# Four threshold counts of a tile in one step, threshold moves split between ScalarE and GpSimd, output three steps closer

**Profile.** The page is one execution under the profiler, slowest core; times in us unless marked ns, Lnnn a source line. Parts: engine busy times, 40 slices in busy tenths (PEclk is TensorE's granted clock), DMA queues, the critical chain, the costliest instruction groups (busy, mean ns, idle before and its releaser), DMA issues.

```text
span 694.2 us, 8155 instructions
## 1 busy us (share of the span) xinstructions
PE 589.0 (85%) x2374; PEld 256.9 (37%) x2374; DVE 537.7 (77%) x646; ACT 525.3 (76%) x659; POOL 349.2 (50%) x721
## 2 busy tenths in 40 slices
PE   0578896999999999999999999999999988055573
PEld 0233342444444444444444444444444433022221
DVE  4671856688888888888888888888888898677751
ACT  3436477679989988998888998998998988864322
POOL 0202731246556556556556556556556566565631
PEclk9877897999999999999999999999999999577786
DMA  9931121446464546464445554546444453233351
GB/s 343 389 100 47 22 55 36 85 77 112 101 122 91 123 69 143 70 134 87 110 89 121 91 122 91 123 91 122 92 91 93 91 92 76 45 77 76 78 104 46
DMA packets 184480, 71.61 MB, mean 103 GB/s; under 512 B 168048, under 2 KB 176240, under 8 KB 183792
## 3 DMA queue, kind: packets, MB, share of 16 engines
q1 hardware_dynamic: 184432, 71.07, 46.5%
HBM read 20.72 MB, written 8.39 MB: 42 GB/s over the span
## 4 chain that ended last, share of the span: by engine, by line
PE 28%; POOL 19%; issue 18%; DVE 6%; DMA 3%; ACT 1%; DVEq 0%; POOLq 0%; ACTq 0%
PE z_ps L805 8%; PE o_ps L821 8%; PE o_ps L815 8%; POOL nmean L328 4%; PE u_ps L791 4%; POOL rs L337 3%; DMA hT<-hh 3%; POOL x1b L345 2%; POOL b L340 2%; DVE m L650 2%; POOL x1g L349 1%; DVE w_sb L645 1%; DVE z_sb L703 1%; DVE hh L639 1%; ACT hh L504 1%
## 5 line engine op out<-in xcount | busy, mean ns | idle before, releaser
L480 ACT ACTIVATE junk<-z_sb,t_col 128x2048 f16<-128x2048 f32 x128 | 254.8, 1992 | 41.1 <-POOL t_col L383 41.1
L805 PE MATMUL z_ps<-t_syn,xhT 128*128 128x512 f16 x1024 | 226.2, 379 | 0.6 <-issue 0.6
L791 PE MATMUL u_ps<-weff,xT_sb 128*128 128x512 f32 x256 | 132.8, 667 | 32.8 <-DVE weff L578 16.8
L805 PEld LDWEIGHTS z_ps<-t_syn,xhT 128*128 128x128 f16 x1024 | 100.0, 98 | 131.8 <-issue 18.5
L345 POOL TENSOR_TENSOR x1b<-x1s,vecs 128x512 f32<-128x512 f32 x32 | 42.8, 1339 | 198.7 <-DVE z_sb L703 198.6
L815 PE MATMUL o_ps<-t_out,hT 128*128 128x512 f16 x512 | 123.6, 397 | 6.7 <-DMA hT<-hh 6.7
L821 PE MATMUL o_ps<-t_out,hT 128*128 128x512 f16 x512 | 117.4, 383 | 3.4 <-DMA hT<-hh 3.4
L669 DVE SCALAR_TENSOR_TENSOR z_sb<-z_ps,sc,bias_z 128x1024 f32<-128x1024 f32 x64 | 81.6, 1278 | 49.6 <-PE z_ps L805 49.6
L703 DVE SCALAR_TENSOR_TENSOR z_sb<-z_sb,thr 128x2048 f32<-128x2048 f32 x32 | 75.3, 2352 | 31.8 <-issue 16.3
L639 DVE TENSOR_TENSOR hh<-z_sb,hh 128x2048 f16<-128x2048 f32 x32 | 84.5, 2639 | 3.2 <-ACT hh L504 3.2
L791 PEld LDWEIGHTS u_ps<-weff,xT_sb 128*128 128x128 f32 x256 | 51.5, 212 | 89.6 <-issue 88.6
(11 more groups left out here) (114 smaller groups left out, 514.4 us busy)
## 6 DMA issues: line engine op xcount, KB each, us to landing
xT_sb<-in_xT SPq DMA_DIRECT2D x16, 512.0 KB, 4.8
out_y<-y_sb SPq DMA_DIRECT2D x32, 256.0 KB, 2.3
z_sb<-in_w_synT SPq DMA_DIRECT2D x4, 1024.0 KB, 13.0
z_sb<-in_w_outT SPq DMA_DIRECT2D x2, 1024.0 KB, 18.7
hh<-in_w_outT SPq DMA_DIRECT2D x2, 1024.0 KB, 13.7
weff<-in_wT SPq DMA_DIRECT2D x1, 1024.0 KB, 5.5
w_sb<-in_dwT SPq DMA_DIRECT2D x1, 1024.0 KB, 7.7
bias_z<-in_b_syn SPq DMA_DIRECT2D x1, 1024.0 KB, 17.4
```

Source lines behind the costliest of these rows:

```text
L480: a_.activation(junk[:, done[0] % 2, :], z_sb[:, t % ZS, :], ACT.Sign, bias=bias, scale=-1.0, accum_out=signs[:, t % CS:t % CS + 1]).then_ ...
L791: last = mm(u_ps[:, :], xT_sb[:, j, k, (t % 2) * P:(t % 2 + 1) * P], weff[:, k, :], start=k == 0, stop=k == KD - 1)
L805: last = mm(z_ps[:, c, b * BANK:(b + 1) * BANK], xhT[:, j, h * KD + k, :], t_syn[:, k, n0:n0 + BANK], start=k == 0 and h == 0, stop=k == K ...
```

**Starting point.**

- median time: 695.01 us
- profiled execution: 695.96 us, span 694.2 us
- busy share PE / DVE / ACT / POOL: 85% / 77% / 76% / 50%
- PE busy in 300 to 400 us: 99.49 us
- PE busy in 600 to 650 us: 24.76 us, at a granted clock of 0.73
- mask `below` (L645), mean: 2345 ns
- `top8` (L650), mean: 2294 ns
- evacuation of one half (L669), mean: 1278 ns
- GpSimd `nmean` (L328), mean: 2091 ns

**Computes.**

```python
def reference(x, W, target_W, delta_W, W_syn, b_syn, W_out, b_out, gamma, beta):
    # x: 8 x 512 x 512 tokens (4096 x 512), W_syn: 2048 x 512, W_out: 512 x 2048
    x = _layernorm(x + einsum('bsi,oi->bso', x, W + delta_W))
    z = x @ ternary_quant(W_syn).T + b_syn            # 4096 x 2048
    k = int(2048 * (1.0 - 0.9))                       # 204
    thresh = top_k(z, k)[:, -1:]
    hidden = where(z >= thresh, relu(z), 0.0)
    out = hidden @ ternary_quant(W_out).T + b_out
    f = layernorm(x + out, gamma, beta)
    return _layernorm(x + f)
# ternary_quant(W): clip(round(W / mean|W|), -1, 1) * mean|W|
```

**Patch.** The counts 0, 1, 2 and 3 of a tile are all made in the tile's own step, and count 4 in the next. The moves after counts 0 and 1 are one small ScalarE instruction each; those after counts 2 and 3 are GpSimd's. The old gate on small deviations and the old lower bound on the threshold go from the first moves. Selection comes in step t+2, the output product in t+3, second norm and output in t+4. The negated means of the second and third norm are two GpSimd instructions with semaphores of their own. The fill is written out by hand: ScalarE makes one side of the ternary synapse weights with Sign, VectorE takes over one of the four sums of absolute output weights and the scaling of the vectors. The starting constant SPREAD goes from 1.2965 to 1.295.

```diff
-L_SEL, L_MM3, L_LN2, L_OUT = 4, 5, 6, 7
-A_LN1, A_MM1 = 2, 3
+L_SEL, L_MM3, L_LN2, L_OUT = 2, 3, 4, 4
+A_X, A_LN1, A_MM1 = 1, 3, 3
...
+            def first_step(t):
+
+                act.wait_ge(counted, count_no(t, 0))
+                a_.activation(t_col[:, t % 2, 1:2], signs[:, t % 2, 0:1], ACT.Identity,
+                              bias=start[:, 3:4], scale=start[:, 2:3]).then_inc(t_first, 1)
+
+            def second_step(t):
+
+                act.wait_ge(counted, count_no(t, 1))
+                act.wait_ge(base_made, t + 1)
+                a_.activation(t_col[:, t % 2, 2:3], signs[:, t % 2, 1:2], ACT.Identity,
+                              bias=base[:, t % 2:t % 2 + 1], scale=start[:, 2:3]).then_inc(t_second, 1)
...
+            for s in range(1, LAST + 1):
+                l, e, a = s - L_MM3, s - L_OUT, s + A_LN1
+                if live(s):
+                    count(s, 0)
+                if live(s):
+                    first_step(s)
+                if live(a):
+                    square1(s, a)
+                if live(l):
+                    square2(s, l)
                 if live(s - 1):
...
+                    count(s - 1, 4)
+                if live(s):
+                    count(s, 1)
+                    second_step(s)
+                    count(s, 2)
+                if live(a):
+                    ln1_out(s, a)
+                if live(s - 1):
+                    hi_h(s - 1)
+                if live(s):
+                    count(s, 3)
+                if live(a):
+                    hi_x(a)
+                if live(e):
+                    ln3_out(s, e)
+                if live(l):
+                    square3(s + 1, l)
```

GpSimd's loop, and `update`, which works on one column of one tile for r = 2 and r = 3 (two instructions before count 3 on a tile's own deviations, then crossing, damping, slope and move):

```diff
+            for s in range(LAST + 1):
+                l, e = s - L_MM3, s - L_OUT
+                if live(l):
+                    mean_r(l)
+                if live(s):
+                    second_base(s)
+                if live(l + 1):
...
+                    add_bout(l + 1)
+                if live(s + A_LN1) or live(l) or live(e):
                     scales(s)
...
                 if live(l):
...
+                    add_beta(l)
+                if live(s):
+                    update(s, 2)
+                if live(l):
+                    mean_v(l)
+                if live(s):
+                    update(s, 3)
```

VectorE's and TensorE's loops:

```diff
+            for s in range(3, LAST + 1):
+                f, l, d, a = s - L_SEL, s - L_MM3, s - L_LN2, s + A_X
                 if live(f):
                     below(f)
                     top8(f)
                     select(f)
...
+                if live(d):
+                    centre(s, d)
+                if live(a):
+                    lo_x(a)
                 if live(f):
                     general(f)
                     hidden(f)
                 if live(d):
...
                     add_v(s, d)
+                if live(s):
+                    evac(s, 0)
+                if live(f):
+                    lo_h(f)
+                if live(s):
+                    evac(s, 1)
                 if live(l):
...
+                    add_r(l)
...
+            for s in range(2, LAST + 1):
+                f, l = s - L_SEL, s - L_MM3
+                if live(s):
+                    mm2(s, 0)
                 if live(l):
                     if l == 0:
                         pe.wait_ge(t_out_made, KD)
                     mm3_hi(l)
+                if live(f):
+                    flags(s, f)
+                if live(l):
                     mm3_lo(l)
...
+                if live(s):
+                    mm2(s, 1)
                 if live(s + A_MM1):
                     mm1(s + A_MM1)
```

More of the change, by code:

```diff
@@ L33 @@
 ROUNDS = 5
-SPREAD = 1.2965
+SPREAD = 1.295
 MIDDLE = TOPK - 4.5
@@ L109, in postln_kernel @@
         b3 = sb("b3", [P, 2])
[L112 to L117, removed]
+        t_col = sb("t_col", [P, 2, ROUNDS])
+        base = sb("base", [P, 2])
+        slope = sb("slope", [P, 2, ROUNDS])
+        dev = sb("dev", [P, 2, ROUNDS])
+        signs = sb("signs", [P, 2, ROUNDS])
+        tmp = sb("tmp", [P, 4])
+        start = sb("start", [P, 5])
         m8 = sb("m8", [P, 2, 8])
@@ L139, in postln_kernel @@
         o_ps = [pb(f"o_ps{k}", [P, BANK]) for k in range(OS)]
-        neg = hT[:, 0, 0, :, :].rearrange("p k t -> p (k t)")
+        neg_syn = hT[:, 0, 0, :, :].rearrange("p k t -> p (k t)")
+        neg_out = hT[:, 1, 1, :, :].rearrange("p k t -> p (k t)")
+        side = [hT[:, j, 1 - j, 8 * k:8 * (k + 1), :].rearrange("p k t -> p (k t)") for j in range(2) for k in range(2)]
         syn_in = [z_sb[:, k, :] for k in range(KD)]
-        out_in = [z_sb[:, KD + k, :] for k in range(2)] + \
-                 [hh[:, k, :, :].rearrange("p h n -> p (h n)").bitcast(FP32) for k in range(2)]
+        out_in = [hh[:, k, :, :].rearrange("p h n -> p (h n)").bitcast(FP32) for k in range(2)] + \
+                 [z_sb[:, KD + k, :] for k in range(2)]
         dw_in = w_sb[:, :].rearrange("p (k n) -> p k n", k=KD)
@@ L164, in postln_kernel @@
         scaled = sem("scaled")
+        over = sem("over")
         t_syn_made = sem("t_syn_made")
@@ L184, in postln_kernel @@
         z_evac = sem("z_evac")
-        t_reset = sem("t_reset")
         counted = sem("counted")
+        t_first = sem("t_first")
+        base_made = sem("base_made")
+        t_second = sem("t_second")
         update_step = sem("update_step")
-        updated = sem("updated")
+        updated = [sem(f"updated{r}") for r in (2, 3)]
         masked = sem("masked")
@@ L210, in ln_no, with count_no @@
             return s + A_LN1 + 1
[L212 to L217, removed]
+        def count_no(t, r):
+            s = t + (r == ROUNDS - 1)
+            whole = 4 * upto(s - 1) + upto(s - 2)
+            order = [0] * live(s) + [4] * live(s - 1) + [1, 2, 3] * live(s)
+            return whole + order.index(r) + 1
         block = ctx.enter_context(nc.Block())
@@ L271, in store @@
                 sp.dma_start(out_v[:, t:t + 1, :], y_sb[:, j:j + 1, :]).then_inc(stored[j], 16)
[L273 to L276, removed]
+            transpose_x(0)
+            load(2)
+            for s in range(LAST + 2):
+                if s % 2 and (s + 5) // 2 < PAIRS:
                     load((s + 5) // 2)
[L278 to L281, removed]
+                if live(s + A_X):
+                    transpose_x(s + A_X)
                 if live(s - L_SEL):
                     transpose_hi(s - L_SEL)
+                    transpose_lo(s - L_SEL)
+                if live(s - 1 - L_OUT):
+                    store(s - 1 - L_OUT)
             for j in range(2):
@@ L356, in step @@
                 return steps_made[0]
[L358 to L367, removed]
-                pool.wait_ge(update_step, crossed)
-                damp = step(g.tensor_scalar(q[2], q[0], 0.0, -DAMP, ALU.is_lt, ALU.mult))
-                pool.wait_ge(update_step, squared)
-                far = step(g.tensor_scalar(q[3], q[1], GATE ** 2, None, ALU.is_gt))
-                pool.wait_ge(update_step, damp)
[L373 to L399, removed]
-                if live(s):
[L401 to L404, removed]
-                    scales(s)
[L406 to L412, removed]
-                if live(l):
[L414 to L420, removed]
@@ new lines, in second_base, with update @@
+            def second_base(t):
+                pool.wait_ge(t_first, t + 1)
+                g.tensor_tensor(base[:, t % 2:t % 2 + 1], t_col[:, t % 2, 1:2], start[:, 4:5], ALU.add).then_inc(base_made, 1)
+            def update(t, r):
+                j = t % 2
+                signed, new, old = signs[:, j, r:r + 1], dev[:, j, r:r + 1], dev[:, j, r - 1:r]
+                before = slope[:, j, r - 1:r] if r > 2 else start[:, 2:3]
+                q = [tmp[:, k:k + 1] for k in range(4)]
+                if r == 2:
+                    pool.wait_ge(counted, count_no(t, 1))
+                    made_old = step(g.tensor_scalar(old, signs[:, j, r - 1:r], SIGN_MID, None, ALU.add))
+                    pool.wait_ge(update_step, made_old)
+                pool.wait_ge(counted, count_no(t, r))
+                crossed = step(g.tensor_scalar(q[0], signed, SIGN_MID, old, ALU.add, ALU.mult))
+                made_dev = step(g.tensor_scalar(new, signed, SIGN_MID, None, ALU.add))
+                pool.wait_ge(update_step, crossed)
+                damp = step(g.tensor_scalar(q[1], q[0], 0.0, -DAMP, ALU.is_lt, ALU.mult))
+                move = new
+                if r == ROUNDS - 2:
+                    pool.wait_ge(update_step, made_dev)
+                    squared = step(g.tensor_scalar(q[2], new, new, None, ALU.mult))
+                pool.wait_ge(update_step, damp)
+                damped = step(g.tensor_scalar(slope[:, j, r:r + 1], q[1], before, before, ALU.mult, ALU.add))
+                if r == ROUNDS - 2:
+                    pool.wait_ge(update_step, squared)
+                    move = q[3]
```

(136 more changed lines are left out.)

219 lines of the change are left out of this document (78 added, 141 removed).

**Outcome.** Run time went down by 4.0%.

The changed kernel takes 665.80 us, median of four runs (664.71 to 667.51), beside 694.11 us for the kernel before: ratio 0.960, 95% interval 0.953 to 0.967. The profiled execution took 665.84 us with a span of 664.0 us, 30.2 us less than the span before.

What follows compares the result with a forecast made beforehand. The prediction took TensorE to bound the middle, at 17.65 us per tile. From 695 us it took 36 for the drain and 3 for the fill, and added 10 for a new loop: 666 us, in 8 of 10 cases 649 to 685.

Steps and rivals of the forecast that it cites:

- 36 us less in the drain: After the last synapse product: 113.3 us before, less 56 us left afterwards and 21 us moved ahead, giving 36 us less.
- the 56 us it expected there afterwards: After the last synapse product: one tile's chain from five counts to closing product and end, about 52 us, with ordering losses 56.
- 21 us for three output products: At the drain: three of six remaining output products, 7.1 us each, move ahead of the last synapse product's end, +21 us.
- The fill, forecast as 3 us: At the start: the reordered fill saves 3 us, as the first output product still waits for a whole tile.
- TensorE as the bound of the middle: In the middle: full-clock products fill TensorE's 17.65 us per tile; the change removes no product, so a tile cannot get cheaper.
- The new loop, forecast as 10 us: In the middle: evacuation through count 4, selection, gating and halves takes near 18.0 us, 0.35 us over TensorE's step, 28 times: +10 us.
- the low half was put at 2.6 us: In the middle: the low half's term in the new loop's sum of 17.3 us before handovers; the listed terms include 2.6.
- The other side: In the middle: GpSimd threshold moves with slow pow calls enter the loop; step 19.1 us, 41 us more, time 697; no separate chance.

**Why the time was right and the reason was not.**

The time was forecast as 666 us, range 649 to 685 us, and measured as 665.8 us. The direction and the size hold, but the step that carried the sum, 36 us less in the drain, was read wrongly, and that the terms still added up to the measured time is luck.

- **Main cause, as measured.** The change brings the first selections sooner: the top-8 of tile 3 starts at 133.4 us and not at 165.6 us, 32.2 us sooner, beside a gain of 30.2 us in the span. From there each tile costs one step of 17.6 to 17.7 us in either kernel, 492.3 us and 495.5 us for 28 tiles, and 36 us and 35 us close the program.
- **What brings them sooner, part one: depth.** Depth is how many steps a tile waits from its first count to its output. With only the depth of the kernel before put back (one count of a tile per step, output three steps later), the changed kernel took 678.6 us, 12.8 us more, where the forecast priced the depth in the drain at 36 us; tile 3 was reached at 151.6 us, 18.2 us later. It isn't linear: with one of the three steps put back it took 665.6 us. The first top-8 came 8.9 us later there, but the three steps behind it took 50.1 us and not 57.0 us, since all output weights were made ahead of the first selection and not half of them behind it. That one step also shows that depth, in the drain, costs nothing by itself.
- **Part two: the order inside a step.** At equal depth the changed kernel still reaches tile 3 14.0 us sooner than the kernel before (151.6 against 165.6), and 7.1 us of that lie in the three steps behind the first selection, 49.1 against 56.1 us. With the old order of TensorE and VectorE put back on top of the old depth, these three steps took 56.7 us. In the old order the flag is followed by the first product and the whole synapse product of the next tile, 3.5 and 6.9 us, then evacuation 1.3, mask 2.4, top-8 2.3 and selection 0.7 us, about 17.1 us and handovers, also in a step in which TensorE has time to spare; behind the very first selection it took 20.2 us, 3 us of them by a slow clock (below). The changed kernel masks before it evacuates and puts the flag in the middle of the output product. That run went to 752.4 us through a new wait later on, so the order is shown for these three steps alone. One order turned by itself brings nothing: with the synapse products ahead of the first product in four steps of the old kernel it took 701.3 us, 7 us more than the kernel before beside it.
- **What stays open.** The other 6.9 us of the 14.0 lie ahead of the first top-8 (102.6 against 109.5 us, at equal depth). Five synapse products come ahead of it in either kernel, and the second half of the fifth is evacuated at 96.9 us and at 105.9 us. No run isolates which part of the new fill does that. A further 4 us between equal depths lie after tile 3 and weren't isolated either. The split threshold moves and the new starting constant were in every variant of the changed kernel, so their share isn't known. Depth 12.1 us in spans, the three steps 7.1, and these 6.9 and 4.1 us are the 30.2 us.
- **What does not bring them.** The old weight preparation, put back alone, gave 665.6 us. Scales of the first norm ahead of the threshold update, in the first steps of the old kernel, gave 694.1 us. Reordering the old drain gave 690.8 us, 4.5 us less than the kernel before beside it, but only 1 us of that between the top-8 of tile 25 and the end.
- **The drain, forecast as 36 us less.** The forecast took what follows the last synapse product, 113.3 us, less the 56 us it expected there afterwards and 21 us for three output products that move ahead of that point. By this bookkeeping it is right: 56.5 us follow that product now. As a cause it failed. I took the time ahead of that product as set by TensorE's work. It is set by selections, one per step, and the synapse products run some whole steps ahead of them. With one step of depth put back, 18 us more followed the last synapse product, and it ended 18.4 us earlier, not 7.1: the total stood still. The last three steps of the old drain took 17.1 to 17.3 us although TensorE was idle half the time, and the last two of the changed one 17.4 and 17.0 us.
- **The fill, forecast as 3 us.** This was the same error from the other side: the first output product "still waits for a whole tile", but that tile needs five steps in one kernel and two in the other. Measured, the first top-8 alone came 33.0 us sooner. The two errors cancel because both sums end at the same last instruction; nothing in the forecast made sure of it.
- **TensorE as the bound of the middle.** Nearly right before: it was busy 99.5% between 300 and 400 us, yet the old loop of flag, products, evacuation and top-8 comes to about the same 17.56 us. After the change the forecast had a new loop set the step in its place, and that is so: with 1.7 us of products per tile left out, the mean step was 17.71 us against 17.73.
- **The new loop, forecast as 10 us.** It exists, and count 4, selection, flag, gating and high half belong to it: moving one 0.75 us instruction out from between the selection and the reading of the flag shortened the mean step to 17.65 us. Its size was 0.35 us over the old step in the forecast and is 0.1 us by the flags and 0.15 us by the top-8; 3.2 us were given back in 28 tiles, not 10. One term is known to be too large: the low half was put at 2.6 us, its mean before, and took 2.29 us after. Whether that is the whole of the miss wasn't tested.
- **The other side, a step of 19.1 us by slow GpSimd moves.** The step stayed at 17.7 us. GpSimd's moves did stretch (below), but the counts waited only 10.9 us for them in the whole program.

**What to carry to other kernels.**

In a software pipeline with a serial loop per tile, as here, count from the first tile that enters the loop: time to the first one, steps times the loop, and the exit after the last. The shorter pipeline gained at the start, by the fill steps that were no longer needed; how much follows the last product of an engine was no measure of the drain, since that engine had just run further ahead. And look at what an order puts between one pass of the loop and the next: products that stand there are paid for in the first steps even when nothing else is to be done.

**What the runs showed of the hardware.**

A GpSimd instruction that met a VectorE instruction with two inputs in SBUF, the on-chip memory, ended with it. From the timeline of the changed kernel (start us, us):

```profile
299.48 2.35 DVE L779 SCALAR_TENSOR_TENSOR z_sb<-z_sb,thr 128x2048 f32<-128x2048 f32 x1 [0.87 <-DVE flag L758]
...
300.62 1.34 POOL L387 TENSOR_SCALAR tmp<-signs,dev 128x1 f32<-128x1 f32 x1 [1.98 <-ACT junk L507]
...
305.87 0.37 POOL L387 TENSOR_SCALAR tmp<-signs,dev 128x1 f32<-128x1 f32 x1 [2.01 <-ACT junk L507]
...
306.02 1.28 DVE L745 SCALAR_TENSOR_TENSOR z_sb<-z_ps,sc,bias_z 128x1024 f32<-128x1024 f32 x1
...
308.33 2.35 DVE L718 SCALAR_TENSOR_TENSOR w_sb<-z_sb,t_col 128x2048 f32<-128x2048 f32 x1 [0.31 <-POOL t_col L406]
308.38 2.38 POOL L332 TENSOR_SCALAR nmean<-sums 128x1 f32<-128x1 f32 x1
```

The same line took 1.34 us beside the gating and ended 0.13 us after it, and 0.37 us beside an evacuation that reads PSUM. The 2.38 us of the negated mean are the 2.35 us of the mask. So the GpSimd mean of over 2 us of this small instruction is mostly a wait for VectorE: 28 of the 32 in the changed kernel took 2.38 us, and two in the drain 0.21 us. The Trainium skill, "SBUF — State Buffer", section "Who interferes with whom", says that a VectorE instruction with two SBUF inputs contends with a GpSimd instruction that reads SBUF, over a shared port pair that it calls "an exclusive lock". The trace agrees: the two ended 0.13 and 0.08 us after VectorE's.

After a gap TensorE came back slow. Windows of the kernel before (stretch, us, busy PE, PEld, DVE, ACT, POOL, granted clock, DMA share, GB/s), a first product without and with a gap of 6.5 us ahead of it:

```profile
95.40:98.80 3.40, 3.40 (x10) 1.40 (x9) 3.23 (x4) 3.40 (x5) 0.00 (x0) 1.00 0.03 6
112.50:119.00 6.50, 6.50 (x9) 2.56 (x9) 3.37 (x4) 2.64 (x4) 1.27 (x1) 0.53 0.21 40
```

The first ran at the level of 2.4 GHz, the second nearly all at that of 1.2 GHz, and the product took 6.7 us and not 3.6 us. It is 3 us of the 20.2 us step behind the first selection of the kernel before.
